# Rescheduling attention tiles behind a recurrence: new phases, one pace for the later tiles, and a new order for the last tile

### Which function is being tuned?

```python
def cell(h, x):                       # 512 steps, D = 512
    gi = x @ W_ih + b_ih
    gh = h @ W_hh + b_hh
    ...
    r = jax.nn.sigmoid(i_r + h_r)
    z = jax.nn.sigmoid(i_z + h_z)
    n = jnp.tanh(i_n + r * h_n)
    h_new = (1.0 - z) * n + z * h
...
q = (_rmsnorm(x @ w_q_a, q_a_ln) @ w_q_b).reshape(b, s, H, DQ)
ckv = x @ w_kv_a
...
scores = jnp.einsum('bqhd,bkhd->bhqk', qf, kf) * scale
scores = jnp.where(mask[None, None], scores, jnp.finfo(scores.dtype).min)
p = jax.nn.softmax(scores, axis=-1)
o = jnp.einsum('bhqk,bkhd->bqhd', p, v).reshape(b, s, H * DV)
return o @ w_out
...
x = x + _L0_attn_ref(_L0_cond_ref(cond_2048, x, ...), ...)
x = x + _L0_ffn_ref(_L0_cond2_ref(x, ...), ...)
```

### What was edited?

The first tile's parts come at other phases: the rope projection and the other projection now share a step, the rotation has a step to itself ahead of the scores, and everything from the scores on comes three steps later; its special cases at the tile's end go. The last tile but one (tokens 384 to 447) had a pace of 5 steps and phases of its own; it now has the pace of 6 and the phases of the other 64-row tiles. Its last unit's `values`, `copy_o` and `output`, and the tile's `add_attention` and `sum_blocks`, then fall behind step 511; they are issued among the latents of the last tile, in place of two groups of `warm` matmuls (8 and 4). In the last tile, the projections of unit v+1 are issued ahead of unit v's softmax rather than after it on ScalarE and VectorE, the probabilities of unit v-1 are turned in the same turn of the loop, and the drain is written out, with 8 `warm` matmuls at its end instead of 4 ahead of the last output and 8 behind.

```diff
--- before.py
+++ after.py
@@ -51,19 +51,15 @@
 
 
 FIRST_UNIT = 12
-PACE = {P: 3, HALF_P: 6, "last": 5}
-PHASES = {P: dict(project_rope=0, project=1, copy_q=1, rotate=1, scores_latent=3, scores_rope=3, row_max=3, exponent=4,
-                  normalise=4, turn_probs=6, copy_probs=6, values=8, copy_o=8, output=11),
+PACE = {P: 3, HALF_P: 6}
+PHASES = {P: dict(project_rope=1, project=1, copy_q=1, rotate=2, scores_latent=6, scores_rope=6, row_max=6, exponent=7,
+                  normalise=7, turn_probs=9, copy_probs=9, values=11, copy_o=11, output=14),
           HALF_P: dict(project_rope=1, project=2, copy_q=2, rotate=1, scores_latent=4, scores_rope=5, row_max=5,
-                       exponent=6, normalise=6, turn_probs=8, copy_probs=8, values=12, copy_o=12, output=15),
-          "last": dict(project_rope=2, project=2, copy_q=2, rotate=3, scores_latent=4, scores_rope=5, row_max=5,
-                       exponent=6, normalise=6, turn_probs=8, copy_probs=8, values=11, copy_o=11, output=13)}
-
-AT_END = {P: {2: dict(output=14), 1: dict(values=11, copy_o=11, output=14)},
-          HALF_P: {2: dict(output=14), 1: dict(values=14, copy_o=14, output=17)}, "last": {}}
+                       exponent=6, normalise=6, turn_probs=8, copy_probs=8, values=12, copy_o=12, output=15)}
+AT_END = {P: {}, HALF_P: {2: dict(output=14), 1: dict(values=14, copy_o=14, output=17)}}
 WARM = 4
-WARM_LATENTS = (8, 4, 14, 6)
-WARM_DRAIN = (4, 8)
+WARM_LATENTS = (14, 6)
+WARM_DRAIN = 8
 WARM_MIX = (4, 24, 8, 6)
 HALF_TW = TW // 2
 
@@ -87,17 +83,20 @@
     parts = {}
     at = 0
     for g, (q, _) in enumerate(UNITS[:FIRST[-1]]):
-        pace = "last" if q == len(TILES) - 2 else TILES[q][1]
+        pace = TILES[q][1]
         if g == FIRST[q]:
             at = max(at, sum(TILES[q]) + FIRST_UNIT)
-        phases = {**PHASES[pace], **AT_END[pace].get(FIRST[q + 1] - g, {})}
+        before_last = q == len(TILES) - 2
+        phases = {**PHASES[pace], **({} if before_last else AT_END[pace].get(FIRST[q + 1] - g, {}))}
         for name, phase in phases.items():
             parts.setdefault(at + phase, []).append((name, g))
         if g + 1 in FIRST:
             parts.setdefault(at + phases["output"], []).append(("add_attention", g))
             parts.setdefault(at + phases["output"] + 1, []).append(("sum_blocks", g))
         at += PACE[pace]
-    return parts
+    late = {part for step, names in parts.items() if step >= T for part in names}
+    assert late == {(name, FIRST[-1] - 1) for name in ("values", "copy_o", "output", "add_attention", "sum_blocks")}
+    return {step: names for step, names in parts.items() if step < T}
 
 
 def key_chunks(q):
@@ -712,35 +711,46 @@
                 stay_warm(rz_bank[0:1, 0:2 * P], wqk[:, 0, 0, 0:2 * P], count)
 
             pe.wait_ge(turned, 3 * T)
-            warm(WARM_LATENTS[0])
+            values(FIRST[-1] - 1)
             for m in range(QC):
                 latent_q(last, m)
             for i in range(2):
                 latent_kv(last, i)
-            warm(WARM_LATENTS[1])
+            output(FIRST[-1] - 1)
             spread_keys(last)
             square_sums(last)
-            warm(WARM_LATENTS[2])
+            warm(WARM_LATENTS[0])
             spread_rms(last)
-            warm(WARM_LATENTS[3])
+            warm(WARM_LATENTS[1])
             value_rows(last)
-            for v in range(FIRST[-1], NU + 2):
-                if v < NU:
-                    if rope_leads(v):
-                        project_rope(v)
-                    project(v)
-                if FIRST[-1] <= v - 2:
-                    turn_probs(v - 2)
-                if FIRST[-1] <= v - 3:
-                    output(v - 3)
-                if v < NU:
-                    scores_latent(v)
-                    scores_rope(v)
-                if FIRST[-1] <= v - 2:
+            first = FIRST[-1]
+
+            def projections(g):
+
+                if rope_leads(g):
+                    project_rope(g)
+                project(g)
+
+            projections(first)
+            for v in range(first, NU):
+                scores_latent(v)
+                scores_rope(v)
+                if v >= first + 2:
                     values(v - 2)
-            warm(WARM_DRAIN[0])
+                if v + 1 < NU:
+                    projections(v + 1)
+                    if v >= first + 1:
+                        turn_probs(v - 1)
+                    if v >= first + 2:
+                        output(v - 2)
+            turn_probs(NU - 2)
+            turn_probs(NU - 1)
+            values(NU - 2)
+            output(NU - 3)
+            values(NU - 1)
+            output(NU - 2)
             output(NU - 1)
-            warm(WARM_DRAIN[1])
+            warm(WARM_DRAIN)
 
         @block.scalar
         def _(act):
@@ -940,20 +950,26 @@
                 keep_state(t)
 
             last = len(TILES) - 1
+            output_high(FIRST[-1] - 1)
             for i in range(2):
                 squares(last, i)
             keep_keys(last)
             query_high(last)
             keep_value_rows(last)
-            for v in range(FIRST[-1], NU + 2):
-                if v < NU:
-                    copy_q(v)
-                if FIRST[-1] <= v - 2:
-                    copy_probs(v - 2)
-                if v < NU:
-                    exponent(v)
-                if FIRST[-1] <= v - 2:
-                    output_high(v - 2)
+            first = FIRST[-1]
+            copy_q(first)
+            for v in range(first, NU):
+                if v + 1 < NU:
+                    if v >= first + 2:
+                        output_high(v - 2)
+                    copy_q(v + 1)
+                exponent(v)
+                if v >= first + 1:
+                    copy_probs(v - 1)
+            output_high(NU - 3)
+            copy_probs(NU - 1)
+            output_high(NU - 2)
+            output_high(NU - 1)
             act.wait_ge(blocks_summed, NBLK)
             act.activation(block_parts[:, 0], block_t[:], ACT.Copy).then_inc(blocks_high, 1)
 
@@ -1228,20 +1244,27 @@
                 between(t)
 
             last = len(TILES) - 1
+            copy_o(FIRST[-1] - 1)
             for i in range(3):
                 keep_latents(last, i)
             mean_squares(last)
+            add_attention(last - 1)
             rms_on_diagonal(last)
             scale_latents(last)
             query_low(last)
-            for v in range(FIRST[-1], NU + 2):
-                if v < NU:
-                    rotate(v)
-                    row_max(v)
-                if FIRST[-1] <= v - 2:
-                    copy_o(v - 2)
-                if v < NU:
-                    normalise(v)
+            sum_blocks(last - 1)
+            first = FIRST[-1]
+            rotate(first)
+            for v in range(first, NU):
+                row_max(v)
+                if v + 1 < NU:
+                    if v >= first + 2:
+                        copy_o(v - 2)
+                    rotate(v + 1)
+                normalise(v)
+            copy_o(NU - 3)
+            copy_o(NU - 2)
+            copy_o(NU - 1)
             add_attention(last)
             sum_blocks(last)
 
```

### What did one profiled run look like?

The page is one execution under the profiler, slowest core; times in us unless marked ns, Lnnn a source line. Parts: engine busy times, 40 slices in busy tenths (PEclk is TensorE's granted clock), DMA queues, the critical chain, the costliest instruction groups (busy, mean ns, idle before and its releaser), DMA issues. The chain is left out here.

```text
span 1567.5 us, 88973 instructions; the slowest of 8 cores (1559.8 to 1567.5 us)
## 1 busy us (share of the span) xinstructions
PE 1472.7 (94%) x38603; PEld 1146.9 (73%) x38603; DVE 1060.8 (68%) x5542; ACT 757.0 (48%) x4211; POOL 85.5 (5%) x159
## 2 busy tenths in 40 slices
PE   5999999999999999999999999999999999999998
PEld 4777776777777877777777776777777777777677
DVE  3566666777776777787777877766667666665443
ACT  4566655654444544444444444444445444444322
POOL 0000100001100000101110110000000000000000
PEclk9999998999999999999999999999999999999989
DMA  9212233421100000111111111000000000001300
GB/s 274 70 51 70 71 99 99 129 94 52 42 14 4 4 24 27 50 35 45 34 44 34 45 44 34 21 4 4 4 4 4 4 4 4 4 4 31 135 1 14
DMA packets 20935, 67.80 MB, mean 43 GB/s; under 512 B 4928, under 2 KB 7744, under 8 KB 20032
## 3 DMA queue, kind: packets, MB, share of 16 engines
q0 software_dynamic: 9984, 31.47, 6.9%
q1 hardware_dynamic: 10560, 30.65, 6.1%
HBM read 55.29 MB, written 6.82 MB: 40 GB/s over the span
## 5 line engine op out<-in xcount | busy, mean ns | idle before, releaser
L443 PEld LDWEIGHTS bank<-h_parts,late 128*128 128x128 f16 x8192 | 433.4, 96 | 117.6 <-issue 109.9
L443 PE MATMUL bank<-h_parts,late 128*128 128x2 f16 x8192 | 478.5, 165 | 1.3 <-issue 0.9
L446 PE MATMUL bank<-h_parts,late 128*128 128x4 f16 x8192 | 471.9, 165 | 0.0
L446 PEld LDWEIGHTS bank<-h_parts,late 128*128 128x128 f16 x8192 | 438.8, 96 | 0.0
L764 ACT ACTIVATE n_coef<-pre 128x4 f32<-128x4 f32 x512 | 106.9, 209 | 558.4 <-DVE pre L977 558.4
L428 PE MATMUL bank<-late,h_parts 128*2 128x256 f16 x8192 | 315.1, 272 | 63.1 <-DVE h_parts L997 57.1
L983 DVE STREAM_TRANSPOSE turn<-bank 128x128 f32<-128x128 f32 x512 | 162.0, 316 | 229.8 <-PE bank L435 225.3
L435 PE MATMUL bank<-late,h_parts 128*2 128x256 f16 x8192 | 316.8, 274 | 0.0
L428 PEld LDWEIGHTS bank<-late,h_parts 128*2 128x2 f16 x8192 | 150.4, 81 | 200.3 <-DVE h_parts L997 176.6
L435 PEld LDWEIGHTS bank<-late,h_parts 128*2 128x2 f16 x8192 | 195.1, 84 | 32.3 <-DVE h_parts L1002 1.0
L997 DVE TENSOR_TENSOR_SCAN h_parts<-h_coef,bank 128x32 f16<-128x32 f32 x512 | 112.8, 220 | 127.9 <-ACT bank L768 127.9
(11 more groups left out here) (180 smaller groups left out, 1727.2 us busy)
## 6 DMA issues: line engine op xcount, KB each, us to landing
raw<-in_ffn POOLq DMA_DIRECT2D x96, 256.0 KB, 3.2
fold_in<-in_fold SPq DMA_DIRECT2D x16, 576.0 KB, 4.1
late<-tern_scratch SPq DMA_DIRECT2D x3, 2048.0 KB, 16.3
wqk_mem<-in_w_hh SPq DMA_DIRECT2D x4, 768.0 KB, 12.1
wvo_mem<-in_w_ih SPq DMA_DIRECT2D x4, 768.0 KB, 16.6
tern_scratch<-abs_out POOLq DMA_DIRECT2D x24, 128.0 KB, 2.4
tern_scratch<-tern_piece POOLq DMA_DIRECT2D x24, 128.0 KB, 2.3
w_rope_in<-in_w_rope SPq DMA_DIRECT2D x8, 192.0 KB, 4.4
```

Of the source, the lines that this page charges most:

```text
L443: pe.matmul(n_terms[:, m, 1:5:2], w_low[:, c, RZ + m * P:RZ + m * P + P], h_parts[:, c, 6:7].to_broadcast([P, 2]), start=(m == 0 and c == ...
L446: mm = pe.matmul(n_terms[:, m, 1:5].rearrange("p (i s) -> p i s", i=2), w_high[:, c, RZ + m * P:RZ + m * P + P], h_parts[:, c, 4:6].unsque ...
```

### What were the times without the change?

| | |
|---|---|
| median of 3 runs | 1579.9 us (1574.17 to 1587.63) |
| profiled execution | 1569.08 us |
| its span, slowest core | 1567.5 us (cores 1559.8 to 1567.5) |
| PE busy | 1472.7 us (94%) |
| PEld (weight loads) busy | 1146.9 us (73%) |
| DVE busy | 1060.8 us (68%) |
| ACT busy | 757.0 us (48%) |

### Did it help?

The edit saved 0.51% of the run time.

The changed kernel takes 1564.01 us (median of 8 runs, 1561.75 to 1567.6), the kernel before 1571.61 us (8 runs, the three shown earlier among them, 1566.47 to 1587.63). The ratio is 0.9949, 95% interval 0.9926 to 0.9972: faster by half a per cent, about 8 us with 4.4 to 11.6 inside the interval. The kernel before came out 8 us lower over eight runs than over the three that were shown ahead of the prediction.

The account below looks back on a forecast made before the run. The recurrence was taken to set the time up to 1445 us. Terms of -1, -2.5 and -3 us sum to -6.5 us, rounded to -7 or -8 with small waits: 1572 us, between 1563 and 1580.

Parts of the forecast that it names:

- small waits: Unlocated waits beside the three named places; they round the summed -6.5 us to -7 or -8 us.
- The forecast term: Last tile, behind the recurrence: fill and drain together give -3 us, the steady part nothing.
- this mechanism: Last tile's fill: copying the second unit's queries waits for the first unit's exponent; most of 0.98 us idle TensorE goes.
- The drain: Last tile's end: idle stretches such as 0.76 us get filled, and 0.60 us of warm matmuls go.
- no gaps in the tile's steady part: Last tile between fill and drain: TensorE has no gaps, so nothing comes back there.
- Forecast -1 us: First tile's attention in the recurrence: net of rotation leaving the normalising step and projections sharing one step, -1 us.
- The loss: First tile, every second unit: projections of 0.67 and 0.66 us share a step and overrun TensorE's gap.
- The failed step: Last tile but one: units 6 steps apart instead of 5, one unit's values and output leaving the recurrence, -2.5 us.
- ways to become slower: First tile's projections and last tile's drain: about 1585 us; slower by over 1% at 0.15 to 0.03: chance 0.03.
- The paired projections: First tile: sharing a step might hold up each of their steps by some 0.5 us.
- a shorter drain: After the last tile: might let TensorE's clock, at 9 tenths or less in the mixing, stay low for longer.

### Why was the prediction right in sum, and where a term of it failed?

The forecast was 7 or 8 us less: 3 us in the last tile, 1 us behind the first tile's attention, 2.5 us behind that of the last tile but one, and about 1 us more for small waits that it did not name. Measured were about 8 us (ratio 0.9949, 0.9926 to 0.9972). The traces account for 6.2 of them: 3.3, 1.1 and 0.8 us in these three places and 1.0 us in a fourth, steps 268 to 340. So the sum is right in part by luck: one term was three times too large, and the gain in the fourth place, which was not foreseen, stood in for a part of it. The forecast time of 1572 us also stood on a median of three runs that eight runs put 8 us lower, so the measured 1564.01 us lies near the low end of the range, 1563 to 1580.

**Main cause: the order of the last tile, behind the recurrence.** From the scan of the last step to the mixing, the kernel took 54.48 us before and 51.16 us after, on the median core. With the new order of the last tile as the only change, that stage took 51.10 to 51.12 us on every core and the recurrence kept its times. The forecast term was -3 us, measured -3.3, but its parts were off both ways.

- The fill, the time until the first unit's values, gave most of it, 2.09 us. ScalarE and VectorE used to copy and rotate the next unit's queries behind the softmax of the unit before; TensorE waited 0.98, 0.27, 0.51 and again 0.27 us. With only these two swaps undone, the waits returned (0.97, 0.27, 0.50, 0.27) and the fill took 11.84 us again instead of 9.75, while the rest kept its new time. The forecast named this mechanism but counted one of the waits, 0.98 us.
- A copy of 0.27 us whose input was ready at 1457.60 us, when the projection ended, started on ScalarE at 1458.25, behind the exponent that stood ahead of it. The Trainium skill, "PSUM — Partial Sum Buffer", section "Engine vs sequencer instructions", says that the queues of ScalarE and VectorE are strictly first in, first out; this trace agrees.
- The drain, behind the sixth unit's values, gave 0.7 us (9.93 to 9.23), forecast as up to 1.4 from an idle stretch and four matmuls. A new idle stretch of 0.99 us, for the last unit's normalising, took part of it back.
- The forecast said that TensorE has no gaps in the tile's steady part, so that nothing comes back there. That was wrong by 0.6 us. Each unit's output waited 0.18 us for its operand, seen only in the weight loads; in the changed kernel, where ScalarE copies ahead of the exponent, that wait is gone, and a unit takes 0.12 us less. The Trainium skill, "Perfetto Trace Analysis", section "Identifying the Most-Contended Engine", says that TensorE's matmul busy share is not a good measure of how close a kernel is to its roofline, because pipelined matmuls look smaller in the trace, and points to the weight loads' share as one to use instead. This trace bears out the caution: the matmul rows showed no idle where the load rows showed 0.18 us.

**The first tile: the size came out by luck, half of the account was right.** Forecast -1 us, measured -1.1 in its own stretch. The forecast set a gain, the rotation leaving the step in which VectorE also normalises, against a loss, the two projections sharing a step. The gain came: steps of 3.00 us, in which the chain's transpose had stood behind the rotation and started 1.63 us after the scan, became 2.83, where it starts at 1.51. The loss hardly did: with the projections in one step, TensorE's products of the state start 0.12 us late for every second unit, and the two steps around them take 5.59 us where they took 5.63. So steps 140 to 191 gave 1.96 us, twice the forecast. But at step 192 one step takes 3.53 us instead of 2.70, because an output and values of the first tile, now three steps later, meet the latents of the next tile: 0.83, 0.44 and 0.86 us of matmuls. The special cases for the tile's end, which the change removed, had kept them apart.

**Not foreseen: 1.0 us in steps 268 to 340.** VectorE's wait of over 1 us for a weight load, in one step, is gone on every core. With the first tile's phases alone changed it is gone as well, so it comes from them: the background work on the weights takes the steps that attention leaves free, and it shifted. It is a matter of where things happen to fall, not of the design.

**The failed step: the last tile but one, forecast -2.5 us, measured -0.8.** The change gave this tile a unit every six steps instead of five, with the phases of the middle tiles, and moved its last unit's values and output behind the recurrence. The forecast took the tile's excess over the middle tiles, 0.08 us a step, as mostly due to the shorter pace, to come back when the pace is that of the middle. The traces show in its place that the excess hangs on what is put into each single step. A step takes 2.70 us as long as the attention work put into it fits in the gaps that the chain leaves; where TensorE's matmuls exceed theirs, the state's products start late and the step grows by as much (0.63 us behind the scan instead of 0.28 in a step of 3.05). A unit's values, eight matmuls that take 1.33 us together, cost 0.35 us under either pace, because 448 keys need four chunks for each of two heads; in the tile before, with 384 keys and six matmuls, the steps that hold them took 2.70 us. With the values alone moved by one step, the step of 3.05 us fell to 2.70 and the next grew from 2.72 to 3.42.

Summed over the 51 steps of this stretch, the time above 2.70 us a step fell from 6.05 to 5.22 us. Of this, 0.36 us went because the eighth unit's values left the recurrence, and 0.95 because a turn of the probabilities no longer stands behind an output (3.04 us) but beside a projection (2.91 us). Single steps took 0.48 back, 0.43 of it in a new step of 3.13 us, in which VectorE's rotation of the first unit held up the chain. With only the last tile's order or only the first tile's phases changed, the stretch kept 143.76 us, so the 0.8 us belong to this tile's own change; its pace, its phases and the moved unit were not run apart.

What the forecast named as ways to become slower did not come about. The paired projections held up their steps by 0.12 us and not by 0.5. The mixing and the network, where a shorter drain was to keep TensorE's clock low for longer, took 67.2 us on the median core before and 67.8 after, in ranges that overlap (65.9 to 68.0 and 64.5 to 68.1), and 66.7 with the last tile's order alone changed: no run shows such an effect.

What stays open: the four stretches sum to 6.2 us, the ratio to about 8 with 4.4 as its lower bound. The difference is within the interval. Steps 90 to 140 took 0.4 us less; for the rest no stretch of the traces shows it on all cores.

### What carries over to other kernels?

In an engine with a fixed order, look at what stands ahead of the instruction that the bottleneck engine waits for: moving a copy of 0.28 us and a rotation ahead of a softmax freed 2.1 us at the fill of a pipeline and cost nothing in its steady part. Work hidden behind a serial chain is to be packed by step, not by average: print the duration of each step and see which ones exceed the floor, since a longer pace gives nothing while one part alone is longer than the gap (eight matmuls of 1.33 us together cost 0.35 us at a pace of five steps and of six). When the order on one engine is changed, change the others with it: in the drain of the last tile, TensorE's old order under the new orders of VectorE and ScalarE took 11.3 us, 1.4 us more than the old order everywhere.

### What did the runs show that was not expected?

The recurrence is regular to a degree that makes it a measuring tool: in steps without much attention work the time from scan to scan is 2.70 us on every core, and differences of 0.05 us between single steps repeat from kernel to kernel, as medians over the cores. A gain that a chip-wide timing with an interval of 0.5% either way can't show (3.4 us of 1570, with the last tile's order alone changed) was read from the traces: that stage took 51.10 to 51.12 us on all eight cores, against 54.46 to 54.49 before.
